# Two adjacent queries on each partition instead of queries 128 apart, in an attention kernel

### What is the reference?

```python
x = _ln(src) * (1.0 + scale) + shift
q = (x @ Wq + bq).reshape(B, S, N_HEAD, HEAD_DIM).transpose(0, 2, 1, 3)
k = (x @ Wk + bk).reshape(B, S, N_HEAD, HEAD_DIM).transpose(0, 2, 1, 3)
v = (x @ Wv + bv).reshape(B, S, N_HEAD, HEAD_DIM).transpose(0, 2, 1, 3)
scores = jnp.einsum('bhqd,bhkd->bhqk', q / math.sqrt(HEAD_DIM), k)
scores = scores + attention_bias
scores = jnp.where(src_mask, -jnp.inf, scores.astype(jnp.float32))
probs = jax.nn.softmax(scores, axis=-1)
ctx = jnp.einsum('bhqk,bhkd->bhqd', probs, v)
x = x + (ctx.transpose(0, 2, 1, 3).reshape(B, S, D) @ Wo + bo)
x = x + _gelu2((_ln(x) * g2 + beta2) @ W1 + b1) @ W2 + b2
# the adapter: down projection, gelu, the batch's expert, up projection, residual, layer norm
```

### Which lines change?

Query 2p+t of a batch, instead of 128t+p, is now on partition p of tile t. A partition's two queries are then neighbours in DRAM, so that each piece of bias is 2 KB instead of 1 KB, and those of x, the mask and the output are twice as long as well. The stacks, the keys and x1T keep the order of the tokens: ScalarE writes x1T with a stride of two and reads it so for the residual, and the score's weight load takes every second column of qstack.

```diff
--- before.py
+++ after.py
@@ -213,20 +213,20 @@
         @block.sync
         def _(sp):
             def load_x(b):
-                sp.dma_start(x_sb[:, b, :, :], x[b].rearrange("(t p) d -> p t d", p=P)).then_inc(x_in[b], 16)
+                sp.dma_start(x_sb[:, b, :, :], x[b].rearrange("(p t) d -> p t d", t=QT)).then_inc(x_in[b], 16)
 
             def load_mask(b):
                 if b >= 2:
                     sp.wait_ge(sm["maskb_ready"], b - 1)
                 sp.dma_start(mask_sb[:, b % 2, :, :],
-                             mask[b, 0].rearrange("(t p) k -> p t k", p=P)).then_inc(mask_in[b % 2], 16)
+                             mask[b, 0].rearrange("(p t) k -> p t k", t=QT)).then_inc(mask_in[b % 2], 16)
 
             def load_bias(b, g):
                 r = (b * NG + g) % RING
                 if b >= 2:
                     sp.wait_ge(sm["turned"], H * (b - 2) + G * (g + 1))
                 sp.dma_start(F[:, r, :, :, :],
-                             fside[b, G * g:G * (g + 1)].rearrange("h (t p) k -> p h t k", p=P)
+                             fside[b, G * g:G * (g + 1)].rearrange("h (p t) k -> p h t k", t=QT)
                              ).then_inc(f_in[r], 16)
 
             sp.dma_start(emb_i[:, :], tstep.rearrange("(o b) -> o b", o=1).to_broadcast([P, B])
@@ -299,8 +299,8 @@
                     sp.wait_ge(sm["y_shifted"], 1)
                 else:
                     sp.wait_ge(sm["last_ready"], FINAL[q] + QT * nb)
-                sp.dma_start(out[b0:b0 + nb].rearrange("b (t p) d -> p (b t) d", p=P),
-                             y[:, b0:b0 + nb, :, :].rearrange("p b t d -> p (b t) d")
+                sp.dma_start(out[b0:b0 + nb].rearrange("b (p t) d -> p b t d", t=QT),
+                             y[:, b0:b0 + nb, :, :]
                              ).then_inc(sm["out_done"], 16)
             sp.wait_ge(sm["out_done"], 16 * len(GROUPS))
 
@@ -449,7 +449,8 @@
                 act.wait_ge(sm["ada_ready"], 2)
                 if b >= 2:
                     act.wait_ge(sm["vp_done"], b - 1)
-                nc.scalar.activation(x1T[:, b % 2, :], MA[:, 0:S], ACT.Identity, bias=ada[:, 1, b:b + 1],
+                nc.scalar.activation(x1T[:, b % 2, :].rearrange("d (p t) -> d t p", t=QT),
+                                     MA[:, 0:S].rearrange("d (t p) -> d t p", t=QT), ACT.Identity, bias=ada[:, 1, b:b + 1],
                                      scale=ada[:, 0, b:b + 1]).then_inc(sm["x1T_ready"], 1)
 
             def residual_out(b):
@@ -457,7 +458,8 @@
                 act.wait_ge(sm["x1T_ready"], b + 1)
                 if b >= 3:
                     act.wait_ge(sm["o_done"], b - 2)
-                nc.scalar.activation(x1bT[:, b % 3, :], x1T[:, b % 2, :], ACT.Identity, bias=col(BO)
+                nc.scalar.activation(x1bT[:, b % 3, :].rearrange("d (t p) -> d t p", t=QT),
+                                     x1T[:, b % 2, :].rearrange("d (p t) -> d t p", t=QT), ACT.Identity, bias=col(BO)
                                      ).then_inc(sm["x1bT_ready"], 1)
 
             def mask_bias(b):
@@ -954,7 +956,7 @@
                     mm(bank[:, :], idb[:, :], maskb[:, n % 2, :, :].rearrange("p t s -> p (t s)"),
                        start=True, stop=False)
                 for t in range(QT):
-                    last = mm(bank[:, t * S:(t + 1) * S], qstack[0:KROWS, n % 2, h, t * P:(t + 1) * P],
+                    last = mm(bank[:, t * S:(t + 1) * S], qstack[0:KROWS, n % 2, h, t:S:QT],
                               kstack[0:KROWS, n % 2, h, :], start=not on_pe, stop=(not on_pe or t == QT - 1))
                 last.then_inc(sm["scores_done"], 1)
 
```

### What did one profiled run look like?

One profiled execution on the slowest core, in us unless ns is written; L12 is line 12 of the kernel. 1 busy time (PEld: TensorE's weight loads), 2 busy tenths in 40 slices (PEclk: granted clock), 3 DMA queues, 4 the chain that ended last, 5 costly groups with the idle time before them and its releaser, 6 DMA issues.

```text
span 260.6 us, 5949 instructions
## 1 busy us (share of the span) xinstructions
PE 225.4 (86%) x1867; PEld 172.6 (66%) x1896; DVE 206.7 (79%) x912; ACT 187.8 (72%) x408; POOL 84.1 (32%) x112
## 2 busy tenths in 40 slices
PE   0517798389999999999999999999999989998991
PEld 0316476356677777777778777777788668866871
DVE  3694688538998799879977997799779998864896
ACT  2420577537879878987898789878987867688580
POOL 3627350203512801280227032603260440010572
PEclk9999999959999999999999999999999999999999
DMA  4994996898599879947994899489938930000005
GB/s 118 329 257 101 241 348 188 186 342 274 156 216 347 267 179 300 338 126 166 270 337 149 175 295 333 132 185 316 321 116 187 343 109 0 3 3 3 0 19 142
DMA packets 51594, 51.59 MB, mean 198 GB/s; under 512 B 4634, under 2 KB 49979, under 8 KB 50556
## 3 DMA queue, kind: packets, MB, share of 16 engines
q1 hardware_dynamic: 50948, 50.43, 69.0%
q10 hardware_dynamic: 616, 0.79, 1.2%
HBM read 45.97 MB, written 5.24 MB: 196 GB/s over the span
## 4 chain that ended last, share of the span: by engine, by line
PE 64%; DVE 15%; issue 7%; DMA 6%; POOL 4%; ACT 3%; SPq 1%; DVEq 0%; POOLq 0%; ACTq 0%
PE bank L914 22%; PE bank L985 11%; PE bank L957 10%; PE bank L1038 6%; PE bank L954 5%; PE bank L1053 4%; DMA qstack<-qparts_dram 3%; DMA kparts_dram<-parts 3%; DVE F L740 3%; DVE F L752 2%; PE bank L936 1%; PE bank L1063 1%; DVE x_sb L876 1%; PE bank L1021 1%; POOL rstd L353 1%
## 5 line engine op out<-in xcount | busy, mean ns | idle before, releaser
L740 DVE CUSTOM_DVE_ANT_0 F<-bank,F 128x256 f32<-128x256 f32 x256 | 96.7, 418 | 33.8 <-PE bank L957 33.6
L508 ACT ACTIVATE PT<-bank 128x512 f32<-128x512 f32 x128 | 72.9, 588 | 20.4 <-PE bank L914 19.6
L914 PE MATMUL bank<-idf,F 128*128 128x128 f32 x512 | 78.9, 277 | 1.4 <-ACT PT L508 1.4
L914 PEld LDWEIGHTS bank<-idf,F 128*128 128x128 f32 x512 | 61.0, 143 | 5.8 <-issue 2.8
L518 ACT ACTIVATE F<-F,mx 128x256 f32<-128x256 f32 x128 | 57.8, 502 | 8.4 <-DVE mx L740 7.8
L957 PE MATMUL bank<-kstack,qstack 72*128 72x256 bf16 x256 | 51.1, 282 | 2.8 <-DMA qstack<-qparts_dram 0.9
L752 DVE TENSOR_SCALAR F<-F,mx 128x256 f32<-128x256 f32 x128 | 43.5, 381 | 0.0
L343 POOL TENSOR_TENSOR F<-F,maskb 128x512 f32<-128x512 f32 x32 | 37.2, 1173 | 2.8 <-DMA F<-in_fside 2.7
L957 PEld LDWEIGHTS bank<-kstack,qstack 72*128 72x128 bf16 x256 | 25.9, 101 | 16.1 <-issue 2.2
L351 POOL TENSOR_SCALAR rstd<-mv 128x2 f32<-128x2 f32 (+2 forms) x16 | 3.6, 226 | 101.2 <-DVE mv L796 89.5
L985 PE MATMUL bank<-PT,vaug 128*32 128x256 f32 x512 | 35.0, 392 | 0.5 <-ACT PT L508 0.5
(11 more groups left out here) (127 smaller groups left out, 309.4 us busy)
## 6 DMA issues: line engine op xcount, KB each, us to landing
F<-in_fside SPq DMA_DIRECT2D x32, 1024.0 KB, 11.9
kstack<-kparts_dram SPq DMA_DIRECT2D x21, 192.0 KB
qstack<-qparts_dram SPq DMA_DIRECT2D x21, 192.0 KB
kparts_dram<-parts SPq DMA_DIRECT2D x8, 192.0 KB, 2.1
qparts_dram<-parts SPq DMA_DIRECT2D x7, 192.0 KB, 2.4
x_sb<-in_x SPq DMA_DIRECT2D x8, 128.0 KB, 6.8
kparts_dram<-parts SPq DMA_DIRECT2D x8, 128.0 KB, 2.1
out<-x_sb SPq DMA_DIRECT2D x3, 256.0 KB, 2.3
```

Source lines behind the costliest of these rows:

```text
L508: nc.scalar.activation(PT[:, k % NPT, :, :], ZB[k % 2][:, :].rearrange("p (t q) -> p t q", t=QT), ACT.Exp, scale=(-1.0 if center_engine(h) ...
L740: last = nc.vector.tensor_tensor_reduce(out=F[:, r, h % G, t, :], in0=SB[h % 2][:, t * S:(t + 1) * S], in1=F[:, r, h % G, t, :], scale=1.0 ...
L914: return mm(dst, src, idf[:, :], start=start, stop=stop, is_transpose=True)
```

### How fast was the old version?

| what | value |
|---|---|
| time, median of 3 runs | 260.48 us (260.17 to 262.97) |
| the profiled execution, its own time | 262.42 us |
| the profiled execution, its span | 260.6 us |
| TensorE matmuls busy | 225.4 us (86%) |
| VectorE busy | 206.7 us (79%) |
| ScalarE busy | 187.8 us (72%) |
| GpSimd busy | 84.1 us (32%) |
| moved by DMA | 51.59 MB in 51594 packets, 198 GB/s mean |
| median from issue to landing of one bias load (1 MB) | 11.9 us |

### Did it help?

The kernel now needs 1.2% less time.

| what | time, us |
|---|---|
| before, median of 20 runs | 261.17 (259.32 to 263.54) |
| changed, median of 20 runs | 259.26 (255.16 to 262.05) |
| ratio of the times, changed to before | 0.9875, 95% interval 0.9835 to 0.9915 |
| profiled execution of the changed kernel, its own time and span | 262.05 and 260.3 |

The changed kernel is about 1% faster: 1.9 us (0.7%) by the medians, 1.25% by the ratio. The means of all 20 runs give 0.992.

The account below looks back on a forecast made before the run. TensorE was taken as the limit in the middle, so gains come only where it waits for data near the start, plus the output: 260.5 - 2 - 0.8 - 1 - 0.2 = 256.5 us, between 252.5 and 261.0.

Parts of the forecast that it names:

- the middle: From 130 to 180 us TensorE is busy 49.61 of 50 us; shorter transfers change nothing and each batch keeps its period.
- 0.2 us for the output: At the kernel's end, the output is latency; its longer pieces save at most 0.2 us.
- the waits near the start: TensorE waits 6.0 us for the expert table and 6.1 us for query stacks; the change can only pay there.
- 6.1 us of waiting for stacks: TensorE's wait for query stacks, placed between 44 and 56 us, where it is busy only 3.15 of 6 us.
- A piece of 2 KB: In the main queue, a 2 KB piece takes 85 to 105 ns instead of 113; bias drains 10 to 20% faster.
- shorter stack transfers: The chain's two stack transfers, 6.78 and 7.10 us, beside or behind bias, together give back about 2 us.
- earlier first stacks and expert table: Near the start these arrive some 1 us earlier, part kept by the vector chain; 0.8 us in the sum.
- less time at the low clock: A shorter wait near 50 us may leave less time at the low clock, about 1 us.
- The other side: A strided query load twice as long exposes about 100 ns for each of 128 heads, 13 us; near 269 us; slower 0.13.

### Why the prediction came out as it did

**The main cause.** Near the start, where TensorE waits for the query and key stacks, these come sooner; a smaller part of the gain comes in the last batch. Between the trace before and the second one of the changed kernel (spans 260.6 and 258.7 us), 1.3 of the 2.0 us are won before the third head of the second batch, 0.6 us in the first half of the last batch and 0.1 us behind it. That the stacks come sooner shows best with TensorE's idle time there filled by repeated matmuls, so that the granted clock was at least 0.99 in every run: behind these matmuls 4.3 us of waiting for stacks remained in the kernel before and none in the changed one, in one trace each, and the medians were 260.77 and 257.31 us, or 0.997 (0.992 to 1.002) and 0.985 (0.978 to 0.991) of the unfilled kernel before on the same chip. The likely reason is that the queues, in which the stacks stand behind bias and x, drain sooner: one piece of 2 KB took 87 ns where two of 1 KB took 102, and from 32 to 38 us, where most of the traffic is bias, they moved 380 GB/s instead of 349. It is argued and not shown, since most of the gain stayed with the bias in pieces of 1 KB again (258.98 us; more in the last paragraph of this section). Unfilled, the change is worth 261.17 against 259.26 us by the medians, or 0.9875 (0.9835 to 0.9915).

**Where the time would move: right for the larger part.** The prediction put nothing on the middle, where TensorE sets the pace, and all but 0.2 us for the output on the waits near the start. The traces agree on the middle: from the third head of the second batch to the last batch the traces of both kernels run in step to 0.02 us at 25.5 us a batch. What it had not foreseen are 0.6 us in the last batch (13.77 instead of 14.35 us for its first eight heads). They come with the long bias pieces: 13.77 to 13.80 us in five traces of kernels that have them, 14.08 to 14.44 in five with pieces of 1 KB, though 14.14 in the one trace where bias is long but held back at the start. The prediction also placed all 6.1 us of waiting for stacks between 44 and 56 us; 1.5 of them end at 30.8 us.

**The size: the sum was too large.** Forecast were 4.0 us; the medians give 1.9 us, and 2.1 when the changed kernel was run again, the ratios 1.25% and 0.94%. The time of 259.26 us lies in the range, which was wide, and whether the kernel is faster by over 1% hangs on the measure. The terms:

- A piece of 2 KB was estimated at 85 to 105 ns instead of 113, and a bias transfer to drain 10 to 20% faster (its own figures give 7 to 25%). The piece took 87 ns, where two of 1 KB took 102, or 15% less. A bias load still took 12.4 us from issue to landing (median) instead of 11.9.
- 2 us were to come from shorter stack transfers. This term failed as it was put. The store of the parts, which precedes them, went from 6.78 to 6.83 us in one trace and 6.21 in another, and the stacks' transfer from 7.10 to 9.22 and 8.43 us. Both start sooner, by 1.5 to 2.5 us, and part or all of that is lost again, likely to the three bias loads behind the stacks, which were issued in 2.46 us instead of 6.64 and run beside them. The stacks landed at 53.36 and 51.55 us against 52.76.
- Holding bias until the stacks had landed did not win that back: their transfer took 7.11 us, the store before it 8.37, and the time was 260.58 us, the level of the kernel before.
- 0.8 us for earlier first stacks and expert table: the first score step started 0.8 and 1.1 us sooner. That is the size forecast, but in the kernel before with its waits filled, which changes nothing ahead of that step, it also came 0.7 us sooner, so the term is within what executions of one kernel differ by.
- 1 us for less time at the low clock: mean granted clock 0.986 instead of 0.983 in runs on one chip, which by my estimate would be 1.6 us less at the 1.2 GHz level ((0.986 - 0.983) x 260 / 0.5) and under 1 us of time. The single traces show no gain: one of the changed kernel has a second low stretch between 30 and 36 us that the one before lacks.
- 0.2 us for the output: its median landing went from 2.3 to 2.1 us, and the end of the kernel behind the first half of the last batch became 0.1 us shorter.

**The other side: it did not come.** The price feared was that the score's weight load, which now takes every second column, takes twice the time. It took 101 ns before and after.
**Which part of the change makes the gain** is only partly settled. With x alone in long pieces the kernel took 0.9978 (0.9935 to 1.0021) of the time before, with everything but x 0.9955 (0.9909 to 1.0000); with the waits filled, 0.9964 (0.9931 to 0.9998) and 0.9883 (0.9816 to 0.9950), where the kernel before, filled, took 0.9970. By these ratios bias, mask and output carry the larger share; by the medians of the filled kernels (258.87 and 257.79 against 260.77 us) x also gains 1.9 us. And the changed kernel with its bias in pieces of 1 KB again, as two transfers per load, still took 258.98 us (0.9934, 0.9887 to 0.9981), so the length of the bias pieces is not shown to be needed near the start. The mask alone, the output alone, and the kernel before with its bias loads split in two were not tried.

### What carries over to other kernels?

Where an engine waits for data, look at what stands ahead of that data in the queue, and in how many pieces: a layout in which a partition takes neighbouring rows halves the number of pieces, and it cost little here, as the strides it needs went to a weight load (101 ns with and without) and to ScalarE off the path. Do not price it by the transfer on the chain alone: the load of the second batch's stacks started 1.5 to 2.5 us sooner and took 1.3 to 2.1 us longer, while the bias loads behind it also entered the queues sooner. And read the start of one recurring step from several traces; it tells at once in which batch the time was won or lost, and whether that repeats.

### What did the runs show of the hardware?

A wait of TensorE costs more than its length: behind the wait for the second batch's stacks the granted clock fell to the 1.2 GHz level, and two heads took 5.2 us instead of the 3.1 us with the wait filled by repeated matmuls. The fill brought the changed kernel from 259.03 to 257.31 us; the kernel before, whose data came later than the fill lasted, took 260.77 with it and 260.43 without.

The rate of 380 GB/s over 32 to 38 us, nearly all read from DRAM, was not expected. The Trainium skill gives about 358 GB/s as the memory limit of one core, half of a stack's 716 GB/s ("DMA: Bandwidth & Descriptors", section "Specifications"). The measurement, with one core running the program, is above that half, and decides.

VectorE's subtraction can be held up by GpSimd. In the trace before, lines of VectorE and then of GpSimd around the start of the last batch (start us, us):

```profile
202.86 0.61 DVE L752 TENSOR_SCALAR F<-F,mx 128x256 f32<-128x256 f32 x2
...
209.49 1.43 DVE L752 TENSOR_SCALAR F<-F,mx 128x256 f32<-128x256 f32 x2
```

```profile
209.36 1.16 POOL L343 TENSOR_TENSOR F<-F,maskb 128x512 f32<-128x512 f32 x1 [0.56 <-DMA F<-in_fside]
```

The same pair of subtractions takes 0.61 us with GpSimd idle and 1.43 us when GpSimd began to add a mask to freshly landed bias just before. The Trainium skill describes a port pair that these two engines take in turn, each for a whole instruction ("SBUF — State Buffer", section "Who interferes with whom"); the trace agrees. In the last batch of the trace before two subtractions were held up so, to 1.17 and 1.34 us; in the first trace of the changed kernel they took 0.58 and 0.66. When GpSimd's additions run depends on when the bias lands; that this makes the 0.6 us of the last batch is likely, but was not isolated.
